# An expert layer of 46 chunks: a lead of 24 gate products, the ups run later in couples, and multiplies of 528 columns on VectorE

## The chip, the cores and the metric

The kernel runs on the 8 NeuronCores of one Trainium2 chip. Each core computes one quarter of one of two sequences and works alone. The metric is the time on the device in microseconds (us) of the slowest of the eight cores. The engines are TensorE (PE, with its weight loads as PEld), VectorE (DVE), ScalarE (ACT), GpSimd (POOL) and SyncE (SP), which issues the DMAs.

## The reference, cut to what matters

Two layers are computed for 2 x 1024 tokens of 128 features. The change touches the second half of the first layer, a mixture of experts with two shared experts, all of hidden size 88:

```python
scores = sigmoid(x @ gate_w.T)                 # 64 experts, 8 groups
# the best 4 groups, in them the best 8 experts, weights normalised, times 2.5
rw = zeros((T, 64)).at[rows, topk_idx].add(topk_w)
def _mlp(x, gw, uw, dw):
    return silu(x @ gw.T) * (x @ uw.T) @ dw.T
expert_out = vmap(lambda g, u, d: _mlp(x, g, u, d))(Wg, Wu, Wd)
out = einsum('eth,te->th', expert_out, rw) + _mlp(x, Sg, Su, Sd)
```

Before it stand a layer norm and an attention over segments of 64 tokens, behind it a mixer with two directions and a block-sparse feed-forward; "the attention stage" and "the tail" below are these two.

## The kernel before, in words

**One core's work.** A core holds a window of 264 tokens (its 256 and 4 at each side). The program is written by hand, engine by engine, with counted semaphores: no scheduler moves anything, and each engine runs its own list in order. All experts are computed for all tokens. Their hidden units are cut into 46 chunks of 128: 2 shared ones, and 44 that belong to four teams of 16 experts with 11 chunks each (`TEAM_CHUNKS`).

**A chunk.** `gate_up` makes the gate product and the up product. Each is three float32r matmuls of 128x128 by 264 columns (`three_parts`, L2778 to L2780), since weights and tokens are split in a rounded high part and a rest. The gate goes to one of two PSUM banks of `g_ps`, the up to one of two of `u_ps`. ScalarE takes the gate through Silu into `SG` (L2871). VectorE multiplies it with the up straight from PSUM into `TP` (L2988), and multiplies `TP` with the routing weights of the chunk's team in `rb_ps` (L2982). `down` is one float32 matmul, two instructions in the trace (L3020), that adds the chunk to `acc`. `spread` fills `rb_ps` for a team: three matmuls, six in the trace (L3011).

**The lead.** The routing weights are found by some 30 short VectorE operations (L2935 to L2975), and they end late. So the first `LEAD` = 12 chunks do without VectorE: ScalarE copies the up out of PSUM as well (L2867), and GpSimd multiplies (L2886). Then TensorE does the two shared downs, spreads team 0, and from chunk 12 on it runs the gate and the up of chunk c and the down of chunk c - 12. The last 12 downs stand alone at the end.

**The split weights.** ScalarE rounds a chunk's gate and up (L2235 in the attention stage, L2862 later), GpSimd makes the rest (L2175, L2880), for a ring of 14 slots. The first 14 are made in the attention stage. In the expert stage chunk c + 2 is rounded behind the Silu of chunk c, from c = 12 on, and GpSimd stands ready for it only behind its 12 multiplies.

**The loads.** A chunk's gate, up and down lie side by side in `wm`. 18 chunks come in four DMAs in the attention stage, 28 in two DMAs that SyncE issues as the expert stage begins (L2841).

**Behind the last down** GpSimd has prepared constants of the tail (`gpsimd_last`, L2896), and the tail runs as a chain through all engines.

## Time and profile before

| what | value |
|---|---|
| time, median of 3 runs | 204.87 us (203.87 to 205.21) |
| span of the profiled execution, slowest core (core 4) | 202.0 us; all cores 193.0 to 202.0 |
| its own time | not on the page; its span is 2.87 us under the median |
| PE busy | 178.9 us (89%) |
| DVE, ACT, POOL busy | 100.6, 91.7, 82.9 us |
| expert stage of core 4, first gate matmul to the sum over the experts | 97.18 to 158.49 us |

The times are those of the whole launch, the span runs from the first to the last instruction of a core. Busy shares are means over stages with different limits, so the rows are read for the expert stage by itself. Matmuls are pipelined: a row of 0.28 us is followed by the next one 0.12 us later, so what counts is the distance between starts.

### The profile page before, as it was taken

To read this page: it belongs to the slowest core of one execution; us is meant where nothing else is said; L and a number is where in the kernel's file an instruction comes from. 1 tells how busy PE (TensorE), PEld (TensorE's weight loads), DVE (VectorE), ACT (ScalarE), POOL (GpSimd) and SP (SyncE) were. 2 spreads that over 40 slices of the span, in tenths; PEclk is the share of its full clock that TensorE was granted. 3 is DMA by queue.
4 is the path that set the end of the run, shared out by engine and by line. 5 is a ranking of instruction groups with operands and counts; after the bars stand their busy time and mean duration, and the time that the engine had idled before them with its cause. 6 is when DMAs were issued, how large, how long until landed. Compare 5 with 4: busy or idle time off the path is not lost.

```text
span 202.0 us, 3695 instructions; the slowest of 8 cores (193.0 to 202.0 us)
## 1 busy us (share of the span) xinstructions
PE 178.9 (89%) x1279; PEld 145.0 (72%) x1282; DVE 100.6 (50%) x355; ACT 91.7 (45%) x235; POOL 82.9 (41%) x133
## 2 busy tenths in 40 slices
PE   7779899999959899787899999999999899989950
PEld 3453677678758698675789799999997668877730
DVE  0211689689952325403891656656659236232520
ACT  4323211477744324616776555555543157532210
POOL 0000548777999121203286786656669100000000
PEclk9965755699995555969999999999999955975797
DMA  4999999200000000005997000000000000000000
GB/s 92 250 306 180 429 275 280 62 3 2 5 0 3 0 0 5 0 0 182 305 301 304 2 3 0 0 5 0 0 3 2 0 0 0 0 5 0 0 26 10
DMA packets 6087, 15.36 MB, mean 76 GB/s; under 512 B 2656, under 2 KB 4080, under 8 KB 5552
## 3 DMA queue, kind: packets, MB, share of 16 engines
q1 hardware_dynamic: 5776, 15.01, 25.3%
q8 instruction: 11, 0.18, 0.4%
q10 hardware_dynamic: 288, 0.07, 0.2%
q14 instruction: 12, 0.10, 0.2%
HBM read 14.95 MB, written 0.13 MB: 75 GB/s over the span
## 4 chain that ended last, share of the span: by engine, by line
PE 44%; ACT 3%; DVE 2%; issue 2%; POOL 0%; DVEq 0%; ACTq 0%
PE own_acc L3020 10%; PE own_g_ps L2778 3%; PE own_g_ps L2780 3%; PE own_g_ps L2779 3%; PE own_u_ps L2779 2%; PE own_u_ps L2778 2%; PE own_u_ps L2780 2%; PE own_u_ps L2481 2%; PE own_rb_ps L3011 1%; PE own_rb_ps L2481 1%; PE own_rb_ps L2544 1%; PE own_acc L2511 1%; PE own_rb_ps L2506 1%; PE own_g_ps L2481 1%; PE own_g_ps L2529 1%
## 5 line engine op out<-in xcount | busy, mean ns | idle before, releaser
L2871 ACT ACTIVATE own_SG<-own_g_ps 128x264 f32<-128x264 f32 x46 | 18.0, 390 | 19.7 <-PE own_g_ps L2780 19.6
L2880 POOL TENSOR_TENSOR own_eWL<-own_W_late,own_eWH 128x256 fp32r<-128x256 f32 x28 | 20.6, 736 | 12.8 <-ACT own_eWH L2862 12.8
L2988 DVE TENSOR_TENSOR own_TP<-own_SG,own_u_ps 128x264 f32<-128x264 f32 x34 | 14.6, 429 | 20.1 <-ACT own_SG L2871 20.1
L2778 PE MATMUL own_g_ps<-own_Hh,own_eWH 128*128 128x264 f32 x46 | 19.5, 423 | 1.7 <-ACT own_SG L2871 0.6
L2028 PEld LDWEIGHTS own_qk_bank<-own_wU,own_wqk 128*128 128x128 f32 x96 | 16.1, 250 | 6.4 <-issue 4.9
L2028 PE MATMUL own_qk_bank<-own_wU,own_wqk 128*128 128x128 f32 (+1 forms) x96 | 18.2, 339 | 1.2 <-DVE own_S L2103 0.8
L2982 DVE TENSOR_TENSOR own_TP<-own_TP,own_rb_ps 128x264 f32<-128x264 f32 x44 | 17.7, 423 | 0.0
L2221 ACT ACTIVATE own_PR<-own_s_bank,own_NM 128x80 f32<-128x80 f32 x48 | 11.7, 325 | 11.9 <-DVE own_NM L2118 11.9
L2175 POOL TENSOR_TENSOR own_eWL<-own_eW,own_eWH 128x256 fp32r<-128x256 f32 x14 | 9.8, 724 | 15.8 <-ACT own_eWH L2235 15.8
L3020 PE MATMUL own_acc<-own_TP,own_W_late 128*128 128x264 f32 x56 | 15.4, 389 | 0.5 <-DVE own_TP L2982 0.5
L2149 POOL TENSOR_TENSOR own_S<-own_S,own_cs 128x256 f32<-128x256 f32 x16 | 13.7, 855 | 4.8 <-DVE own_S L2103 4.8
L2102 DVE TENSOR_TENSOR own_T<-own_qk_bank,own_cs 128x256 f32<-128x256 f32 (+1 forms) x24 | 9.1, 378 | 9.0 <-PE own_qk_bank L2028 8.7
L2193 ACT ACTIVATE own_PT<-own_pt_bank 80x512 f32<-80x512 f32 x12 | 7.0, 592 | 13.8 <-PE own_pt_bank L2005 13.7
L2780 PE MATMUL own_u_ps<-own_Hl,own_eWH 128*128 128x264 f32 x46 | 13.1, 285 | 0.0
L2778 PE MATMUL own_u_ps<-own_Hh,own_eWH 128*128 128x264 f32 x46 | 13.1, 285 | 0.0
L2779 PE MATMUL own_u_ps<-own_Hh,own_eWL 128*128 128x264 f32 x46 | 13.1, 285 | 0.0
L2780 PE MATMUL own_g_ps<-own_Hl,own_eWH 128*128 128x264 f32 x46 | 13.1, 284 | 0.0
L2779 PE MATMUL own_g_ps<-own_Hh,own_eWL 128*128 128x264 f32 x46 | 13.1, 284 | 0.0
L1993 PE MATMUL own_s_bank<-own_K,own_Q 64*64 64x80 f32 (+1 forms) x192 | 12.8, 295 | 0.0
L1993 PEld LDWEIGHTS own_s_bank<-own_K,own_Q 64*64 64x64 f32 (+1 forms) x192 | 10.0, 154 | 3.4 <-issue 2.9
L2886 POOL TENSOR_TENSOR own_TP<-own_SG,own_TP 128x264 f32<-128x264 f32 x12 | 9.0, 754 | 7.6 <-ACT own_SG L2871 7.6
L2778 PEld LDWEIGHTS own_g_ps<-own_Hh,own_eWH 128*128 128x128 f32 x46 | 8.7, 189 | 4.2 <-issue 2.0
(314 smaller groups left out, 405.7 us busy)
## 6 DMA issues: line engine op xcount, KB each, us to landing
own_W_late<-in_wm SPq DMA_DIRECT2D x1, 3840.0 KB, 20.2
own_eW<-in_wm SPq DMA_DIRECT2D x2, 768.0 KB, 9.5
own_eW<-in_wm SPq DMA_DIRECT2D x1, 1536.0 KB, 15.0
own_W_late<-in_wm SPq DMA_DIRECT2D x1, 1536.0 KB, 8.6
own_wqk<-in_wqk SPq DMA_DIRECT2D x1, 1024.0 KB, 8.3
own_wc<-in_cws SPq DMA_DIRECT2D x1, 768.0 KB, 15.4
own_wv<-in_wv SPq DMA_DIRECT2D x1, 512.0 KB, 10.0
own_wo<-in_wo SPq DMA_DIRECT2D x1, 512.0 KB, 10.2
```

Of the source, the lines that this page charges most:

```text
L1993: mm = nc.tensor.matmul(s_bank[SEG * s:SEG * s + rows(n), u % 2, j * KEYS:(j + 1) * KEYS], Q[DH * odd:DH * (odd + 1), par, QG * hh + j, ro ...
L2028: mm = nc.tensor.matmul(qk_bank[:, i % 2, h, 0:width(n, i)], a.wqk[:, 2 * i + h, :], queries(n, w.U) if is_query(i) else tokens(n), start= ...
L2149: nc.gpsimd.tensor_tensor(S[:, i % TURNS, :, at], S[:, i % TURNS, :, at], turn_at(n, i, 1), ALU.mult).then_inc(s_sin, 1)
L2221: ins = nc.scalar.activation(PR[:, u % 4, j, :], s_bank[:, u % 2, j * KEYS:(j + 1) * KEYS], ACT.Exp, scale=DH ** -0.5, bias=NM[:, u % 2, j ...
L2778: nc.tensor.matmul(out, high, moving_high, start=start, stop=False, skip_group_check=True)
L2779: nc.tensor.matmul(out, low, moving_high, start=False, stop=False, skip_group_check=True)
L2780: return nc.tensor.matmul(out, high, moving_low, start=False, stop=stop, skip_group_check=True)
L2871: nc.scalar.activation(SG[:, c % SGS, :], g_ps[:, c % GATES, :], ACT.Silu).then_inc(s_silu, 1)
L2880: nc.gpsimd.tensor_tensor(e.WL[:, c % SPLIT_SLOTS, :, :], loaded(c, slice(0, 2)), e.WH[:, c % SPLIT_SLOTS, :, :], ALU.subtract).then_inc(e ...
L2982: nc.vector.tensor_tensor(TP[:, k % RING, :], TP[:, k % RING, :], rb_ps[:, team(k) % 2, 0:n], ALU.mult).then_inc(s_hh, 1)
L2988: nc.vector.tensor_tensor(TP[:, c % RING, :], SG[:, c % SGS, :], u_ps[:, c % UPS, :], ALU.mult).then_inc(s_late, 1)
L3020: nc.tensor.matmul(acc[:, 0:n], loaded(c, 2), TP[:, c % RING, :], start=c == 0, stop=c == CHUNKS - 1, skip_group_check=True).then_inc(s_do ...
```

## The change: what it does, and the diff

**The lead** is now the gates of 24 chunks (the shared ones and teams 0 and 1) and nothing else: gate, ScalarE's Silu, and a slot of `SG` for each. The four banks of `g_ps` and `u_ps` take turns. There are no copies of ups and no multiplies on GpSimd. Then TensorE waits for all 24 Silus, since ups use two of the banks.

**The couples.** 22 couples follow. Couple i is the chunk 2 + i, whose gate is done, and the chunk 24 + i of teams 2 and 3, whose gate is run now. TensorE runs gate(24 + i), up(2 + i), up(24 + i), and then the two downs of couple i - 2. `silu_times_up` multiplies both Silus with both ups in one instruction of 2 x 264 = 528 columns, `times_routing` both products with the two banks of `rb_ps`. Both ups of the next couple wait for the multiply (`s_tp`), which reads both banks. The bank of team 1 and that of team 3 are spread together at couple 12, behind `times_routing` of couple 10. The two last couples' downs end the stage.

**The split** goes by couples of matrices instead of chunks (again 46 of 256 columns, ring of 14), three of them in the lead, then for four couples ahead. GpSimd makes the routing weights of team 2, then of 1 and 3, between them. **The weights** in `wm` lie in the order of use: 48 matrices in three early DMAs (54 in four before), 90 in two late ones (84 before).

In the tail, `XBC` and `HR` lie in the memory of `SG`; its instructions and waits are the same.

```diff
-LEAD = 12
-SPLIT_AHEAD = 2
-SPLIT_SLOTS = LEAD + SPLIT_AHEAD
-EARLY_LOADS, LATE_LOADS = (2, 4, 4, 8), (8, CHUNKS - 26)
+COUPLES = 2 * TEAM_CHUNKS
+LEAD = SHARED_CHUNKS + COUPLES
+HEAD, GROUP = LEAD + 2 * SHARED_CHUNKS, 10
+SPLITS = LEAD // 2 + 1 + 3 * COUPLES // 2
+SPLIT_SLOTS = 14
+EARLY_LOADS, LATE_LOADS = (8, HEAD - 8, 2 * GROUP), (3 * GROUP, 6 * GROUP)
+AHEAD, LAG, SG_AHEAD, TP_RING = 4, 2, 4, 4
...
@@ scalar
+            split = SPLIT_SLOTS
             for c in range(CHUNKS):
-                if c < LEAD:
-                    act.wait_ge(s_u, c + 1)
-                    nc.scalar.activation(TP[:, c, :], u_ps[:, c % UPS, :], ACT.Copy).then_inc(s_uc, 1)
+                i = c - LEAD
                 act.wait_ge(s_g, c + 1)
...
-                nc.scalar.activation(SG[:, c % SGS, :], g_ps[:, c % GATES, :], ACT.Silu).then_inc(s_silu, 1)
-                if SPLIT_SLOTS <= c + SPLIT_AHEAD < CHUNKS:
-                    round_weights(c + SPLIT_AHEAD)
+                if i >= SHARED_CHUNKS:
+                    act.wait_ge(s_tp, max(1, i - 2))
+                nc.scalar.activation(SG[:, silu_slot(c), :], gate_bank(c), ACT.Silu).then_inc(s_silu, 1)
+                until = SPLIT_SLOTS + c // 6 if i < 0 else LEAD // 2 + 1 + 3 * (i + AHEAD) // 2
+                while split < min(until, SPLITS):
+                    round_weights(split)
+                    split += 1
@@ gpsimd
-            for c in range(LEAD):
-                pool.wait_ge(s_silu, c + 1)
-                nc.gpsimd.tensor_tensor(TP[:, c, :], SG[:, c % SGS, :], TP[:, c, :], ALU.mult).then_inc(s_early, 1)
+            for j in range(SPLIT_SLOTS, SPLITS):
+                if j == SPLIT_SLOTS + 3:
                     pool.wait_ge(s_route, 1)
-                    expand(nc.gpsimd, k).then_inc(s_wide, 1)
+                    expand(nc.gpsimd, 2).then_inc(s_wide, 1)
+                if j == SPLIT_SLOTS + 6:
+                    expand(nc.gpsimd, 1).then_inc(s_wide, 1)
+                    expand(nc.gpsimd, 3).then_inc(s_wide, 1)
+                rest_of_weights(j)
@@ vector
+            def silu_times_up(i):
+                slots = SG[:, 2:4, :] if i < 0 else SG[:, i:i + SG_AHEAD + 1:SG_AHEAD, :]
+                dve.wait_ge(s_u, SHARED_CHUNKS + 2 * i + 2)
+                dve.wait_ge(s_silu, SHARED_CHUNKS if i < 0 else LEAD + i + 1)
+                if i + 1 >= TP_RING:
+                    dve.wait_ge(s_down, 2 * (i + 1 - TP_RING) + 2)
+                nc.vector.tensor_tensor(TP[:, (i + 1) % TP_RING, :, :], slots, u_ps[:, :, :], ALU.mult).then_inc(s_tp, 1)
+
+            def times_routing(i):
+                dve.wait_ge(s_tp, i + 2)
+                dve.wait_ge(s_spread, 2 if i < TEAM_CHUNKS else 4)
+                at = TP[:, (i + 1) % TP_RING, :, :]
+                nc.vector.tensor_tensor(at, at, rb_ps[:, :, 0:n], ALU.mult).then_inc(s_hh, 1)
+
+            silu_times_up(-1)
+            for i in range(COUPLES - 1):
+                silu_times_up(i)
+                if i >= 1:
+                    times_routing(i - 1)
+            times_routing(COUPLES - 2)
+            silu_times_up(COUPLES - 1)
+            times_routing(COUPLES - 1)
@@ tensor
             for c in range(LEAD):
-                gate_up(c)
+                gate(c)
+            pe.wait_ge(s_silu, LEAD)
             for c in range(SHARED_CHUNKS):
-                down(c)
-            spread(0)
...
+                up(c, c, -1)
+            gate(LEAD)
+            spread(0, (s_route, 1))
+            for i in range(COUPLES):
+                if i > 0:
+                    gate(LEAD + i)
+                if i == TEAM_CHUNKS + 1:
+                    pe.wait_ge(s_wide, 3)
+                    spread(1, (s_hh, TEAM_CHUNKS))
+                    spread(3, (s_hh, TEAM_CHUNKS))
+                up(SHARED_CHUNKS + i, 1, i)
+                up(LEAD + i, 0, i)
+                if i == 0:
+                    spread(2, (s_wide, 1))
+                    pe.wait_ge(s_tp, 1)
+                    for c in range(SHARED_CHUNKS):
+                        down(c, 0, c, first=c == 0)
+                if i >= LAG:
+                    down_couple(i - LAG)
+            for i in range(COUPLES - LAG, COUPLES):
+                down_couple(i)
```

How the instructions stand: ScalarE at the start of the lead, before. The names are the tiles above, in brackets stand the semaphores that a row waits for.

```order
L2867 ACTIVATE own_TP<-own_u_ps 128x264 [waits own_r_u]
L2871 ACTIVATE own_SG<-own_g_ps 128x264 [waits own_r_g]
L2867 ACTIVATE own_TP<-own_u_ps 128x264 [waits own_r_u]
L2871 ACTIVATE own_SG<-own_g_ps 128x264 [waits own_r_early,own_r_g]
```

The same place now; the up's banks hold gates.

```order
L2904 ACTIVATE own_SG<-own_g_ps 128x264 [waits own_r_g] x2
L2904 ACTIVATE own_SG<-own_u_ps 128x264 [waits own_r_g] x2
L2904 ACTIVATE own_SG<-own_g_ps 128x264 [waits own_r_g] x2
L2904 ACTIVATE own_SG<-own_u_ps 128x264 [waits own_r_g]
L2896 ACTIVATE own_eWH<-own_eW 128x256 [waits own_r_g,own_e_w2]
```

The copies are gone, and a rounding of weights stands in the lead. Next, TensorE from one chunk to the next before (a stretch that repeats 32 times):

```order
L2778 MATMUL own_g_ps<-own_Hh,own_eWH 128x264 [waits own_r_silu,own_e_wl]
L2779 MATMUL own_g_ps<-own_Hh,own_eWL 128x264
L2780 MATMUL own_g_ps<-own_Hl,own_eWH 128x264
L2778 MATMUL own_u_ps<-own_Hh,own_eWH 128x264 [waits own_r_late]
L2779 MATMUL own_u_ps<-own_Hh,own_eWL 128x264
L2780 MATMUL own_u_ps<-own_Hl,own_eWH 128x264
L3020 MATMUL own_acc<-own_TP,own_eW 128x264 [waits own_r_hh]
```

And TensorE now, one couple (the first row is its gate, `own_r_tp` is the wide multiply of the couple before):

```order
L2801 MATMUL own_g_ps<-own_Hh,own_eWH 128x264 [waits own_e_wl,own_r_silu]
L2802 MATMUL own_g_ps<-own_Hh,own_eWL 128x264
L2803 MATMUL own_g_ps<-own_Hl,own_eWH 128x264
L2801 MATMUL own_u_ps<-own_Hh,own_eWH 128x264 [waits own_e_wl,own_r_tp]
L2802 MATMUL own_u_ps<-own_Hh,own_eWL 128x264
L2803 MATMUL own_u_ps<-own_Hl,own_eWH 128x264
L2801 MATMUL own_u_ps<-own_Hh,own_eWH 128x264 [waits own_e_wl,own_r_tp]
L2802 MATMUL own_u_ps<-own_Hh,own_eWL 128x264
L2803 MATMUL own_u_ps<-own_Hl,own_eWH 128x264
L3063 MATMUL own_acc<-own_TP,own_eW 128x264 [waits own_r_hh]
L3063 MATMUL own_acc<-own_TP,own_eW 128x264
```

Two ups now wait for one multiply, and two downs for one routing multiply. VectorE at the first couples now:

```order
L3018 TENSOR_TENSOR own_TP<-own_SG,own_u_ps 128x528 [waits own_r_silu,own_r_u] x3
L3024 TENSOR_TENSOR own_TP<-own_TP,own_rb_ps 128x528 [waits own_r_spread,own_r_tp]
L3018 TENSOR_TENSOR own_TP<-own_SG,own_u_ps 128x528 [waits own_r_silu,own_r_u]
L3024 TENSOR_TENSOR own_TP<-own_TP,own_rb_ps 128x528 [waits own_r_spread,own_r_tp]
L3018 TENSOR_TENSOR own_TP<-own_SG,own_u_ps 128x528 [waits own_r_down,own_r_silu,own_r_u]
```

45 multiplies of 528 columns stand where 78 of 264 did.

## Rows read from the trace of the kernel before

**Rows 1.** Cores: span and granted TensorE clock.

```profile
core 2: 195.7 us, clock 0.866
core 4: 202.0 us, clock 0.825
core 7: 200.1 us, clock 0.828
```

**Rows 2.** Stretches of core 4: busy time of PE, PEld, DVE, ACT, POOL, clock, DMA.

```profile
97.18:108.40 11.22, 10.17 (x72) 9.25 (x73) 8.89 (x36) 8.69 (x25) 7.47 (x10) 1.00 0.99 308
112.09:151.76 39.67, 39.67 (x272) 37.41 (x273) 24.22 (x64) 21.42 (x62) 26.06 (x37) 1.00 0.01 2
158.49:202.00 43.51, 33.58 (x179) 26.40 (x181) 15.29 (x71) 15.07 (x30) 0.00 (x0) 0.74 0.02 5
```

**Rows 3.** The tail of core 2, the same columns.

```profile
158.80:195.70 36.90, 26.87 (x179) 20.63 (x181) 15.27 (x71) 14.84 (x30) 0.00 (x0) 0.94 0.02 6
```

**Rows 4.** Timeline at the start of the lead: start us, us, what.

```profile
98.63 0.28 PE L2780 MATMUL own_u_ps<-own_Hl,own_eWH 128*128 128x264 f32 x1
98.73 0.39 ACT L2867 ACTIVATE own_TP<-own_u_ps 128x264 f32<-128x264 f32 x1
99.02 0.39 ACT L2871 ACTIVATE own_SG<-own_g_ps 128x264 f32<-128x264 f32 x1
99.55 0.36 PE L2778 MATMUL own_g_ps<-own_Hh,own_eWH 128*128 128x264 f32 x1 [0.64 <-ACT own_SG L2871]
99.75 0.28 PE L2779 MATMUL own_g_ps<-own_Hh,own_eWL 128*128 128x264 f32 x1
```

**Rows 5.** Timeline, TensorE behind the lead.

```profile
108.40 1.05 PE L3020 MATMUL own_acc<-own_TP,own_eW 128*128 128x264 f32 x4
109.29 0.80 PE L3011 MATMUL own_rb_ps<-ident,own_RX 88*128 88x88 f32 x6
109.88 0.37 PE L2778 MATMUL own_g_ps<-own_Hh,own_eWH 128*128 128x264 f32 x1
111.31 0.28 PE L2780 MATMUL own_u_ps<-own_Hl,own_eWH 128*128 128x264 f32 x1
112.09 0.39 PE L2778 MATMUL own_g_ps<-own_Hh,own_eWH 128*128 128x264 f32 x1 [0.50 <-POOL own_eWL L2880]
```

**Rows 6.** Timeline, one late chunk: gate's last matmul, Silu, multiply.

```profile
148.90 0.28 PE L2780 MATMUL own_g_ps<-own_Hl,own_eWH 128*128 128x264 f32 x1
149.22 0.39 ACT L2871 ACTIVATE own_SG<-own_g_ps 128x264 f32<-128x264 f32 x1 [0.47 <-PE own_g_ps L2780]
149.64 0.43 DVE L2988 TENSOR_TENSOR own_TP<-own_SG,own_u_ps 128x264 f32<-128x264 f32 x1 [0.40 <-ACT own_SG L2871]
149.99 0.42 DVE L2982 TENSOR_TENSOR own_TP<-own_TP,own_rb_ps 128x264 f32<-128x264 f32 x1
```

**Rows 7.** Timeline, the end of the stage.

```profile
151.99 0.39 PE L3020 MATMUL own_acc<-own_TP,own_W_late 128*128 128x264 f32 x1
152.37 0.76 DVE L2982 TENSOR_TENSOR own_TP<-own_TP,own_rb_ps 128x264 f32<-128x264 f32 x2
152.84 0.49 PE L3020 MATMUL own_acc<-own_TP,own_W_late 128*128 128x264 f32 x1 [0.46 <-DVE own_TP L2982]
```

**Rows 8.** Groups of VectorE by shape: x count, busy us, mean ns, idle before.

```profile
L1891 DVE TENSOR_TENSOR own_w0XN<-own_w0D,own_w0r_ps 128x384 f32<-128x384 f32 x1 | 0.6, 553 | 0.7 <-PE own_w0r_ps L1850 0.7
L2834 DVE TENSOR_TENSOR own_RX<-own_SF,own_WR 88x384 f32<-88x384 f32 x1 | 0.9, 906 | 0.0
```

**Rows 9.** Timeline, the last routing operation and GpSimd's last work.

```profile
105.96 0.91 DVE L2834 TENSOR_TENSOR own_RX<-own_SF,own_WR 88x384 f32<-88x384 f32 x1
153.44 3.88 POOL L2896 TENSOR_TENSOR own_wc<-own_wc,own_wx 128x384 f32<-128x384 f32 x4
165.97 0.98 PE L2466 MATMUL own_small_ps<-own_wdt,own_wU 128*128 128x4 f32 x4
```

**Rows 10.** The page: the DMA issues of the late weights.

```profile
own_W_late<-in_wm SPq DMA_DIRECT2D x1, 3840.0 KB, 20.2
```

More of the change, by code:

```diff
@@ L2352, in window_prepared, with window_tail @@
     return z
-def window_tail(nc, g, w, m, f, z, banks, sb, sem, out):
+def window_tail(nc, g, w, m, f, z, banks, spare, sb, sem, out):
     n, TS, CH = OWN, OTILES, HID1 // P
@@ L2744, with expert_matrices, split_source @@
 PER_EXPERT = P // TEAM
-GATES, UPS = 2, 2
-SPREAD_AT = tuple(SHARED_CHUNKS + k * TEAM_CHUNKS + 4 for k in range(TEAMS - 1))
+COUPLES = 2 * TEAM_CHUNKS
[5 more added lines that the diff above has]
+AHEAD, LAG, SG_AHEAD, TP_RING = 4, 2, 4, 4
+def expert_matrices():
+    gate, up, down = range(3)
+    order = [(gate, c) for c in range(LEAD)]
+    order += [(up, c) for c in range(SHARED_CHUNKS)] + [(down, c) for c in range(SHARED_CHUNKS)]
+    for i in range(0, COUPLES, 2):
+        a, b = SHARED_CHUNKS + i, LEAD + i
+        order += [(up, a), (up, a + 1), (gate, b), (up, b), (gate, b + 1), (up, b + 1)]
+        order += [(down, a), (down, b), (down, a + 1), (down, b + 1)]
+    return order
+def split_source(j):
+    lead = LEAD // 2 + 1
+    return 2 * j if j < lead else HEAD + GROUP * ((j - lead) // 3) + 2 * ((j - lead) % 3)
 def window_expert_loads(d, e, W, sizes, first):
@@ L2752, in window_expert_loads @@
     start = at
-    for k, chunks in enumerate(sizes):
-        loads.append((W[:, at - start:at - start + chunks, :, :], d["wm"][:, at:at + chunks, :, :], e.s_w[first + k]))
-        at += chunks
+    for k, matrices in enumerate(sizes):
+        loads.append((W[:, at - start:at - start + matrices, :], d["wm"][:, at:at + matrices, :], e.s_w[first + k]))
+        at += matrices
     return loads
@@ L2764, in window_moe_buffers @@
     e = Shared()
[L2765 removed]
+    e.W = sb("eW", [P, sum(EARLY_LOADS), P])
     e.WH, e.WL = sb("eWH", [P, SPLIT_SLOTS, 2, P], F32R), sb("eWL", [P, SPLIT_SLOTS, 2, P], F32R)
@@ L2770, in window_moe_buffers @@
     small = [(e.gate[:, :], d["gateT"], e.s_small), (e.gbias[:, :], d["gbias"], e.s_small)]
-    e.load_of = [k for k, chunks in enumerate(EARLY_LOADS + LATE_LOADS) for _ in range(chunks)]
+    e.load_of = [k for k, matrices in enumerate(EARLY_LOADS + LATE_LOADS) for _ in range(matrices)]
     e.loads = window_expert_loads(d, e, e.W, EARLY_LOADS, 0)
@@ L3003, in spread, with product @@
-            def spread(k):
-                if k == 0:
-                    pe.wait_ge(s_route, 1)
-                else:
-                    pe.wait_ge(s_wide, k)
-                    if k >= 2:
-                        pe.wait_ge(s_hh, (k - 1) * TEAM_CHUNKS)
+            def product(out, which, c):
+                j, k = split_of[place[which, c]]
+                pe.wait_ge(e.s_wl, j + 1)
+                slot = j % SPLIT_SLOTS
+                return three_parts(nc, out, e.WH[:, slot, k, :], e.WL[:, slot, k, :], Hh[:, :], Hl[:, :], True, True)
@@ L3010, in spread, with gate, up @@
+            def gate(c):
+                if c >= 4:
+                    pe.wait_ge(s_silu, c - 4 + 1 if c < LEAD else c - 2 + 1)
+                product(gate_bank(c), 0, c).then_inc(s_g, 1)
+            def up(c, bank, i):
+                if i >= 0:
+                    pe.wait_ge(s_tp, i + 1)
+                product(u_ps[:, bank, :], 1, c).then_inc(s_u, 1)
+            def spread(k, ready):
+                pe.wait_ge(*ready)
                 for t in range(WTILES):
-                    mm = nc.tensor.matmul(rb_ps[:, k % 2, t * WT:(t + 1) * WT],
+                    mm = nc.tensor.matmul(rb_ps[:, 1 - k // 2, t * WT:(t + 1) * WT],
@@ L3012, in spread, with down @@
                                           RX[:, k, t, :], g.ident[0:WT, 0:WT], start=True, stop=True)
                 mm.then_inc(s_spread, 1)
-            def down(c):
-                if c < SHARED_CHUNKS:
-                    pe.wait_ge(*product_done(c))
-                else:
-                    pe.wait_ge(s_hh, c - SHARED_CHUNKS + 1)
-                nc.tensor.matmul(acc[:, 0:n], loaded(c, 2), TP[:, c % RING, :], start=c == 0, stop=c == CHUNKS - 1,
+            def down(c, slot, k, first=False, final=False):
+                nc.tensor.matmul(acc[:, 0:n], loaded(place[2, c], 1)[:, 0, :], TP[:, slot, k, :], start=first, stop=final,
@@ L3045, in _ @@
             for c in range(LEAD):
-                gate_up(c)
+                gate(c)
+            pe.wait_ge(s_silu, LEAD)
             for c in range(SHARED_CHUNKS):
-                down(c)
-            spread(0)
-            for c in range(LEAD, CHUNKS + LEAD):
-                if c < CHUNKS:
-                    gate_up(c)
-                if c >= LEAD + SHARED_CHUNKS:
-                    down(c - LEAD)
-                if c - LEAD in SPREAD_AT:
-                    spread(SPREAD_AT.index(c - LEAD) + 1)
+                up(c, c, -1)
[19 more added lines that the diff above has]
+                down_couple(i)
             tail_tensor(pe)
@@ L3167, in layouts @@
     md = by_teams(a["L0_ffn_Wd"].transpose(0, 2, 1), a["L0_ffn_Sd"].T)
-    L["wm"] = np.stack([mg, mu, md], 2).transpose(1, 0, 2, 3)
+    L["wm"] = np.stack([(mg, mu, md)[which][c] for which, c in expert_matrices()], 1)
     L["w4"] = np.stack([wg, wu, wd, sel], 2).reshape(CHUNKS, P, 4 * P)
```

99 lines of the change are left out of this document (46 added, 53 removed).

## The prediction, made before the changed kernel ran

> **What bounds the kernel now.** I read the cores first: they work alone, the slowest is core 4 [rows 1], and all that follows is its trace. Then I cut its span at the expert stage [rows 2]. From 112.09 to 151.76 us TensorE is busy without a gap at full clock (1.00), while VectorE, ScalarE and GpSimd have 24, 21 and 26 of 39.7 us. So a faster VectorE is worth nothing there by itself: the stage can only lose the time in which TensorE stands. Its unit is the distance of two starts. Three matmuls of a product take 3 x 0.1225 us (0.37), as 99.75 stands 0.20 behind the first matmul after a wait, but the next ones 0.12 behind each other. A matmul behind a wait thus costs 0.08 more [rows 4].
>
> TensorE stands in three places. In the lead, 72 matmuls take 11.22 us where 72 x 0.1225 are 8.82: 2.40 us [rows 2]. Its first part is seen at 98.63: the matmul's slot ends at 98.75, and the next starts at 99.55, 0.14 us behind the end of the first Silu (99.02 + 0.39) [rows 4]. At 111.31 + 0.12 = 111.43 TensorE waits until 112.09 for the rest of split weights, since GpSimd could turn to them only behind its multiplies: 0.66, with the slow start 0.74 [rows 5]. At the end it has finished a down at 151.99 + 0.23 = 152.22 and waits until 152.84 for VectorE: 0.62 [rows 7]. Together 3.76 us, and this is nearly all that there is to win.
>
> **The lead.** Four gates go out at once: 12 x 0.1225 from 97.18 is 98.65. ScalarE's first operation starts at 98.73 behind its table load, in both kernels, and ends at 99.12; TensorE gets the bank 0.14 later, at 99.26. It has stood 0.61, with the slow start 0.69. ScalarE's operations start 0.29 apart although each lasts 0.39 [rows 4], so it keeps ahead of a gate per 0.37, and with four banks a single rounding in between (three in the lead) does not reach TensorE. The 20 other gates take 60 x 0.1225 = 7.35, to 106.69. Then TensorE waits for the last Silu, as the ups need its bank. A Silu starts 0.32 behind the start of its gate's last matmul [rows 6], which is 0.20 behind the end of its slot; it lasts 0.39 and TensorE needs 0.14: 0.73, with the slow start 0.81. The new lead stands 1.50 us where the old one stood 2.40: **0.90 won**. ScalarE loses 12 copies and GpSimd 12 multiplies, both off the path otherwise.
>
> **The split weights.** Splits 14 to 16 are rounded in the lead with GpSimd idle, so the wait at 112.09 goes: **0.74 won**. What is late next? Team 2's routing weights are expanded by GpSimd once VectorE has ended the routing at 105.96 + 0.91 = 106.87 [rows 9]; the spread of team 0 needs that at about 108.6 (107.42 and three products), the spread of team 2 at about 110. Nothing is late. Per couple GpSimd has 1.5 splits of 0.74 (1.1 us) in 2.0. The late weights are issued at the start of the stage; the big DMA takes 20.2 us now and lands at 112 [rows 10]. Its share of the two late DMAs grows from 84 to 90 matrices, so about 113.5; the second is first needed about couple 7, near 124. The early part has 48 matrices for 54, and its roundings come long behind the landing: nothing.
>
> **The wide multiply.** No row shows 528 columns. The nearest are 264 at 0.43 [rows 6] and 384, also with one operand in PSUM, at 0.553 [rows 8]: 1.03 ns for each further column, thus 0.70 for 528. The next operation can start 0.08 before the row ends (149.64 + 0.43 against 149.99) [rows 6], so it holds VectorE 0.62. The lower bound is two at the old distance less nothing, 0.62; the upper is the slowest row per column, 88x384 at 906 ns [rows 8], scaled to 1.25. I take 0.70: that row has both operands in SBUF and a broadcast in them, the 384 row has neither. VectorE then needs 1.24 of a couple's 2.0 us.
>
> **The couples.** TensorE has 9 x 0.1225 + 2 x 0.445 = 1.99 us of work in one (two downs are 109.29 - 108.40 = 0.89 [rows 5]). From the end of both ups to the next up there is now a chain: 0.20 until VectorE starts, 0.70, and 0.05 back (the one that starts at 152.37 lasts 0.42, and TensorE goes on at 152.84) [rows 7]: 0.95. In its cover lie two downs and a gate, 0.89 + 0.37 = 1.26. It holds with 0.31 to spare. Two places lack the cover. Couple 2 has no downs in front of it, only the gate: 0.95 - 0.37 = 0.58, with the slow start **0.66 lost**. At couple 12 the two spreads wait for the routing multiply of couple 10, which stands behind the wide one: 0.20 + 0.62 + 0.70 + 0.05 - 1.26 = 0.31, **0.39 lost** with the slow start. While TensorE waits there, the two ups, the downs and all else of its list wait behind it, and so ScalarE and VectorE.
>
> A rule bears on this. The rows show VectorE reading a bank and TensorE coming back to the same bank only a chunk later. The Trainium skill, page "PSUM — Partial Sum Buffer", section "PSUM bank collisions raise a hardware error", says that two engines must not touch one bank at a time and that the guard belongs on the bank. By it a multiply over two banks locks both for its whole length, and it speaks against this change: with one multiply for each bank the first up could come back some 0.27 us earlier in these two places. It agrees with the two losses and adds none.
>
> **The end.** The last routing multiply ends 0.20 + 0.62 + 0.70 = 1.52 behind the last up, and the downs of couples 19 and 20 take 1.78: no wait, **0.62 won**.
>
> **The downs.** In the long stretch 39.67 us hold 32 chunks of 0.735, 3 spreads of 0.59 (109.88 - 109.29 [rows 5]) and 31 downs: (39.67 - 23.52 - 1.77) / 31 = 0.464 each, but a pair costs 0.445 each. If the difference is the change from one kind of matmul to the other, pairs save up to 44 x 0.019 = 0.8; if it is noise of the starts, nothing. I take **0.3**.
>
> **The sum.** 0.90 + 0.74 + 0.62 - 0.66 - 0.39 + 0.3 = 1.5 us. The profiled span becomes 202.0 - 1.5 = 200.5, and as its span lies 2.87 under the median of 204.87, the time becomes **203.4 us**. The stage (97.18 to 158.49) would be 59.8 us instead of 61.3. Behind it GpSimd must be ready: the constants that it makes behind its last split are done at 153.44 + 3.88 = 157.3, and TensorE asks for the last of them at 165.97 [rows 9], 8.6 us later. The last split now comes behind couple 18, some 2 us nearer to the stage's end, which leaves over 6 us. The tail has the same instructions.
>
> **Rivals.** *The terms are larger.* If pairs save the whole 0.8 and half of the 1.05 newly lost is hidden (VectorE starting earlier than 0.20), the gain is 2.5 and more: 202.3. For it speaks that the row ends of matmuls are modelled; against it, that TensorE's starts in the rows are not. Chance 0.17.
>
> *ScalarE bounds the lead.* If Silus on four banks kept the distance 0.39 of their length, 24 and three roundings of 0.41 would take 10.6 from 98.73, to 109.3, and TensorE would go on at 109.5 instead of 107.4: 2.1 lost, 205.5. The starts 0.29 apart speak against it. 0.05.
>
> *The wide multiply is slow,* and this is the slower case. It decides where two of them fill a couple: above 0.08 + 1.99 / 2 = 1.08 us each. At the 1.25 of the 88x384 row a couple takes 2 x 1.17 = 2.34, 0.35 more, 20 times 7.0 us; with the 1.5 won and the larger waits this is near 210.5. Against it: the multiplies with an operand in PSUM last 0.42 to 0.43 beside a busy GpSimd too [rows 6]. The Trainium skill, page "GPSIMD Engine Reference", section "Specifications", says that GpSimd shares VectorE's SBUF interfaces and that VectorE suffers if it reads two inputs from SBUF; the wide ones read one, and by that page they stay at the short length. 0.07.
>
> *The tail's clock decides.* The tail takes 43.5 us on core 4 at a clock of 0.74 [rows 2], but 36.9 on core 2 at 0.94 [rows 3]. The stage's end moves, and with it where the tail's pauses fall. If core 4's kind of tail becomes rarer, core 7's span stands for the time [rows 1]: 1.9 less, with the 1.5 it is 201.5 (0.13). As much the other way is 205.3 (0.08). With eight cores, of which some have such a tail, the slowest one should mostly have it in both kernels.
>
> **How the numbers follow.** About 1% (2 us) is what a measurement of this kernel can tell from no change. Forecast 0.50, ScalarE 0.05 and the slower clock 0.08 lie within it: 0.63. Larger terms and the faster clock: 0.30 faster by over 1%. The slow multiply: 0.07. The range from 201.3 to 205.6 takes in all but the slow multiply and the outer parts of the others.
>
> **What would show it.** In the new trace: gates 0.37 apart from 99.3 to 106.7; the first up near 107.4; no wait for the split weights; wide multiplies of 0.70; TensorE's waits at couples 2 and 12 and none in the others; the last 4 downs without a wait. I am wrong if every couple shows a wait of TensorE for VectorE, if the multiply is over 1.0 us, or if a split comes late behind the expansions.

## The result and the profile after

The changed kernel took **211.18 us** (median; 210.42 to 212.69), the kernel before beside it 204.62 us (203.87 to 205.21): ratio 1.037, 95% interval 1.030 to 1.043. It is slower by 3.7%, where 203.4 us was predicted. The ratio is taken over the two executions in which neither die lags the other, 211.8 and 212.69 us; the medians of all four give 1.032. The profiled execution of it took 211.8 us.

I first look at the cores: spans and mean granted clock of TensorE in that execution, where the kernel before had [rows 1].

```profile
core 0: 196.5 us, clock 0.883
core 1: 196.7 us, clock 0.832
core 2: 209.3 us, clock 0.747
core 3: 207.1 us, clock 0.767
core 4: 208.1 us, clock 0.764
core 5: 205.3 us, clock 0.780
core 6: 194.1 us, clock 0.848
core 7: 195.5 us, clock 0.920
```

There are two kinds of core, over 8 us apart, and nothing between. Cores 2 to 5 have lower clocks than any core of the kernel before. The row of granted clock in 40 slices tells where. The first is core 2's; the second, from core 0, stays at full clock through the expert stage:

```profile
PEclk9855555799975555999988888888888855765886
```

```profile
PEclk9999985589997555696999999999999999975998
```

Core 2 cut into stretches (busy time of PE, PEld, DVE, ACT, POOL; then clock, DMA share, GB/s), its first gate being at 97.79 and the end of the stage at 165.09:

```profile
97.79:105.28 7.49, 7.20 (x57) 6.99 (x58) 6.71 (x35) 7.46 (x23) 1.74 (x2) 1.00 1.04 312
105.28:113.50 8.22, 7.74 (x53) 7.33 (x53) 1.97 (x4) 3.70 (x11) 2.95 (x4) 0.81 0.81 292
113.50:165.09 51.59, 51.14 (x286) 46.10 (x285) 28.40 (x44) 17.74 (x49) 27.52 (x40) 0.81 0.00 1
165.09:209.30 44.21, 35.56 (x181) 27.25 (x181) 15.37 (x71) 15.07 (x30) 0.00 (x0) 0.67 0.01 4
```

The clock falls from 1.00 to 0.81 in the middle of the lead, 7.5 us behind the first gate, before any multiply of 528 columns has run, and it never comes back to 1.00 in the stage. The tail runs at 0.81 and 0.50, where before it had 1.00 and 0.50 (mean 0.74 in [rows 2]). The fall is seen in the distance of two matmuls, too (start us, us):

```profile
104.75 0.28 PE L2802 MATMUL own_g_ps<-own_Hh,own_eWL 128*128 128x264 f32 x1
104.87 0.28 PE L2803 MATMUL own_g_ps<-own_Hl,own_eWH 128*128 128x264 f32 x1
...
105.38 0.31 PE L2801 MATMUL own_u_ps<-own_Hh,own_eWH 128*128 128x264 f32 x1
105.52 0.31 PE L2802 MATMUL own_u_ps<-own_Hh,own_eWL 128*128 128x264 f32 x1
105.65 0.31 PE L2803 MATMUL own_u_ps<-own_Hl,own_eWH 128*128 128x264 f32 x1
```

0.12 has become 0.135, and a couple takes 2.30 us on core 2 (downs start at 120.62 and 122.92), but 1.98 on core 0 (116.24 and 118.22 below). 22 couples are 7.0 of the 8.0 us by which core 2's stage (67.3) is longer than core 0's (59.3).

**The order itself does what was foretold.** On the four cores at full clock the stage is 59.3 to 59.4 us, where seven of eight cores had 61.3 before. The same rows on core 0, from the first gate (behind the first Silus, at the first up, at couple 2, at a plain couple, at couple 12, at the end):

```profile
101.16 0.39 PE L2801 MATMUL own_g_ps<-own_Hh,own_eWH 128*128 128x264 f32 x1 [0.28 <-ACT own_SG L2904]
...
109.18 0.39 PE L2801 MATMUL own_u_ps<-own_Hh,own_eWH 128*128 128x264 f32 x1 [0.48 <-ACT own_SG L2904]
...
110.21 0.70 DVE L3018 TENSOR_TENSOR own_TP<-own_SG,own_u_ps 128x528 f32<-128x528 f32 x1 [2.97 <-PE own_u_ps L2803]
...
114.69 0.28 PE L2803 MATMUL own_g_ps<-own_Hl,own_eWH 128*128 128x264 f32 x1
...
115.41 0.40 PE L2801 MATMUL own_u_ps<-own_Hh,own_eWH 128*128 128x264 f32 x1 [0.43 <-DVE own_TP L3018]
...
116.24 1.05 PE L3063 MATMUL own_acc<-own_TP,own_eW 128*128 128x264 f32 x4
...
118.22 1.05 PE L3063 MATMUL own_acc<-own_TP,own_eW 128*128 128x264 f32 x4
...
135.15 0.28 PE L2803 MATMUL own_g_ps<-own_Hl,own_eWH 128*128 128x264 f32 x1
...
135.69 1.54 PE L3058 MATMUL own_rb_ps<-ident,own_RX 88*128 88x88 f32 x12 [0.25 <-DVE own_TP L3024]
...
155.62 2.85 PE L3063 MATMUL own_acc<-own_TP,own_W_late 128*128 128x264 f32 x12
```

The lead takes 109.18 - 99.16 = 10.02 us; TensorE then waits for VectorE at couples 2 and 12 and at no other; the last six downs run without a pause. So the loss is nothing that waits: it is the clock, and in one execution four cores show the same program with it (spans of 205.3 to 209.3 us) and four without (194.1 to 196.7).

### The profile page after: what moved, and what is told of

It reads as the page before. It is cut to its first block, busy times and chain, and to the rows that moved or that the text cites. A ratio compares the mean times of both kernels' runs of the same rounds, so it can differ in the third digit from the quotient of the medians.

```text
span 209.3 us, 3627 instructions; the slowest of 8 cores (194.1 to 209.3 us)
## 1 busy us (share of the span) xinstructions
PE 190.2 (91%) x1282; PEld 154.2 (74%) x1282; DVE 99.6 (48%) x322; ACT 86.8 (41%) x223; POOL 73.7 (35%) x121
## 4 chain that ended last, share of the span: by engine, by line
PE 45%; ACT 5%; DVE 2%; issue 1%; DVEq 0%
PE own_acc L3063 12%; PE own_u_ps L2801 3%; ACT own_SG L2904 3%; PE own_u_ps L2803 3%; PE own_u_ps L2802 3%; PE own_u_ps L2485 2%; PE own_rb_ps L3058 2%; PE own_g_ps L2802 1%; PE own_g_ps L2803 1%; PE own_g_ps L2801 1%; PE own_rb_ps L2485 1%; PE own_rb_ps L2548 1%; PE own_g_ps L2485 1%; PE own_acc L2515 1%; PE own_rb_ps L2510 1%
## 5 line engine op out<-in xcount | busy, mean ns | idle before, releaser
L3018 DVE TENSOR_TENSOR own_TP<-own_SG,own_u_ps 128x528 f32<-128x528 f32 x23 | 16.2, 704 | 27.6 <-PE own_u_ps L2803 27.6
L2904 ACT ACTIVATE own_SG<-own_g_ps 128x264 f32<-128x264 f32 x34 | 13.0, 393 | 36.0 <-PE own_g_ps L2803 35.9
L3063 PE MATMUL own_acc<-own_TP,own_W_late 128*128 128x264 f32 x72 | 22.2, 444 | 0.0
L2801 PE MATMUL own_u_ps<-own_Hh,own_eWH 128*128 128x264 f32 x58 | 18.0, 310 | 0.9 <-ACT own_SG L2904 0.5
L2802 PE MATMUL own_u_ps<-own_Hh,own_eWL 128*128 128x264 f32 x58 | 17.6, 303 | 0.0
L3063 PEld LDWEIGHTS own_acc<-own_TP,own_W_late 128*128 128x128 f32 x72 | 14.6, 221 | 1.9
L2801 PE MATMUL own_g_ps<-own_Hh,own_eWH 128*128 128x264 f32 x34 | 15.1, 444 | 0.5 <-ACT own_SG L2904 0.3
L3024 DVE TENSOR_TENSOR own_TP<-own_TP,own_rb_ps 128x528 f32<-128x528 f32 x22 | 15.3, 697 | 0.0
L2801 PEld LDWEIGHTS own_u_ps<-own_Hh,own_eWH 128*128 128x128 f32 x58 | 12.4, 214 | 1.3 <-ACT own_SG L2904 0.7
L2802 PEld LDWEIGHTS own_u_ps<-own_Hh,own_eWL 128*128 128x128 f32 x58 | 12.4, 214 | 0.0
L2803 PEld LDWEIGHTS own_u_ps<-own_Hl,own_eWH 128*128 128x128 f32 x58 | 12.4, 214 | 0.0
```

Source lines behind the costliest of these rows:

```text
L2801: nc.tensor.matmul(out, high, moving_high, start=start, stop=False, skip_group_check=True)
L2802: nc.tensor.matmul(out, low, moving_high, start=False, stop=False, skip_group_check=True)
L2803: return nc.tensor.matmul(out, high, moving_low, start=False, stop=stop, skip_group_check=True)
L2904: nc.scalar.activation(SG[:, silu_slot(c), :], gate_bank(c), ACT.Silu).then_inc(s_silu, 1)
L3018: nc.vector.tensor_tensor(TP[:, (i + 1) % TP_RING, :, :], slots, u_ps[:, :, :], ALU.mult).then_inc(s_tp, 1)
L3024: nc.vector.tensor_tensor(at, at, rb_ps[:, :, 0:n], ALU.mult).then_inc(s_hh, 1)
```

## The experiments

Each group of kernels ran on one chip with its own runs of the kernel before; medians are over all executions of a kernel. Two things are read in each: the stage in the profiled execution (first gate to the sum into wX), and the lowest mean clock of a core in every execution. In 83 executions of the kernel before beside these sets no core was under 0.804. I call a core *fallen* where it is under 0.78 over its whole span. The limit was chosen after the runs, and three of the expectations below count at 0.80, so the table at the end has both. A short fall hardly moves that mean and needs a profile to be seen.

The theories after the result: **A**, the unbroken run of float32r products in the new lead brings the low clock; **B**, the density of the whole stage does, or the wide multiply; **C**, the late weights' DMAs, which now run beside a busier lead; **D**, it came with that chip or moment. What the expectations call the first set are the runs of the result above, the second is group 2.

**Group 1: four ways to lighten the lead.** `pause6` makes TensorE wait for ScalarE three times, `fill2` puts ten bf16 matmuls on zeros between the gates (the expectation of `fill4` says eleven; the trace shows ten), `zerolead` multiplies zeros in the 24 gates, `latedma` issues the late weights behind the lead.

```diff
 for c in range(LEAD):
+    if c in (6, 12, 18): pe.wait_ge(s_silu, c)                  # pause6
+    if c >= 4 and c % 2 == 0: fill(nc, g, acc[:, :], 1)         # fill2
     gate(c)
-    three_parts(nc, out, ..., Hh[:, :], Hl[:, :], True, True)
+    three_parts(nc, out, ..., Hz[:, :], Hz[:, :], True, True)   # zerolead, gates of the lead
+sp.wait_ge(s_g, LEAD)                                           # latedma, ahead of SP's late loads
```

> The changed kernel with three pauses: TensorE waits for all Silus so far before gates 6, 12 and 18 of the lead. Each costs about 0.20 + 0.39 + 0.14 + 0.08 = 0.81 us less what the banks hid, together up to 2.4 us, so the lead is as thin as in the kernel before. Theory A (an unbroken stretch of float32r products in the lead makes the chip lower the granted clock to 0.81): clock 1.00 through the stage on all cores, stage 61.7 us, time 205 us. Theory C (the clock falls for the transfer of the late weights) and theory D (it falls through the couples or by chance of the run): cores at 0.81 as before, stage near 69 us on them, time 213 us.

> The changed kernel with ten matmuls of zeros (bf16, 512 columns, 0.22 us each) between the gates 4, 6, ... 22 of the lead: TensorE stays as busy, but 2.2 us of it switch no data. Theory A (what counts is the work done, current, not the busy time): clock 1.00, stage about 61.5 us, time 205 us. Theory B (what counts is that TensorE is busy without a gap): the clock falls to 0.81 as in the changed kernel, stage 69.5 us on such cores, time 213 us.

> The changed kernel with the tokens of the 24 lead gates replaced by zeros (the gates come out zero, so the output leaves out the first 24 chunks); instructions, lengths and waits are the same. Theory A: the clock is 1.00 through the lead; if the couples alone do not lower it, through the stage, 59.3 us, and the time is 203 us. Theory B (busy time) and C (transfers): the clock falls at 105 us of the trace as in the changed kernel, 211 us.

> The changed kernel with the two DMAs of the late weights issued only when all 24 lead gates are done. The first lands 10 us later, near 119 us, and is needed at about couple 3 to 4 (117 us), so TensorE may wait 1 to 3 us there. Theory C (current or contention of the transfers together with the lead lowers the clock): 1.00 in the lead, time 204 to 206 us. Theories A and B: the clock falls in the lead all the same, 211 to 214 us.

Measured, the kernel before being at 204.94: `pause6` 204.71 (ratio 0.999, 0.993 to 1.005), `fill2` 204.85 (1.003, 0.999 to 1.007), `zerolead` 201.74 (0.983, 0.969 to 0.997; it leaves out what 24 chunks add), `latedma` 203.83 (0.993, 0.988 to 0.999). No core fell in any. That can't be read as four cures, as the unchanged kernel wasn't in the group. Two things stand. Stages of 61.6 and 61.5 us, as before the change, give the time of before. And `latedma` makes the stage longer: ScalarE waits for the weights, and it takes up to 63.6 us (core 2):

```profile
ACT own_eWH L2897 <- DMA own_W_late<-in_wm: 4.6, 2, 4.2
```

**Group 2: the changed kernel again, on another chip.** `after_again` is unchanged, `pause6_again` the control. `narrow` writes each wide multiply as two of 264 columns, and `pause12` keeps one pause.

```diff
-    nc.vector.tensor_tensor(TP[:, slot, :, :], slots, u_ps[:, :, :], ALU.mult).then_inc(s_tp, 1)
+    nc.vector.tensor_tensor(TP[:, slot, 0, :], slots[:, 0, :], u_ps[:, 0, :], ALU.mult)
+    nc.vector.tensor_tensor(TP[:, slot, 1, :], slots[:, 1, :], u_ps[:, 1, :], ALU.mult).then_inc(s_tp, 1)
     # narrow; the multiply by rb_ps alike
+    if c == 12: pe.wait_ge(s_silu, c)                           # pause12
```

> The changed kernel as it is, beside the two other kernels of this set. Theory A (the unbroken lead of float32r products brings the lower clock, wherever it runs): 210 to 212.5 again, cores with 0.81 granted through their expert stage (67 us of stage), the others 59.4. Theory D (the 0.81 came from that one occasion: chip, temperature, chance): about 203.4 to 204.5, no core at 0.81, every stage 59 to 60 us.

> The two multiplies of 528 columns are each written as two of 264 again (nothing else changes). Theory A and D: the lead is the same, so the clock is that of the unchanged kernel; on cores at the full clock the stage grows by little, since VectorE then needs 4 x 0.35 = 1.4 us of a couple's 2.0 in place of 1.24, and the chain at couples 2 and 12 gets 0.1 to 0.2 longer: 0 to 0.5 us over the unchanged kernel. Rival B (the wide multiply is what brings the low clock or the loss): back to 204 or below, with the low clock gone.

> One pause alone: ahead of gate 12 TensorE waits until ScalarE has done all Silus so far (about 0.8 us). Theory A (length of the unbroken run of matmuls): the low clock is rarer or gone, 204.5 if gone; if the load of the whole stage counts it comes back and the time is 210 to 213. Theory D: 0.8 us more than the unchanged kernel on cores at the full clock, the clock as there.

> The three pauses in the lead again (ahead of gates 6, 12 and 18), as the control beside the unchanged kernel on the same chip. Theory A: 204 to 205 and no 0.81, while the unchanged kernel beside it has 0.81 and over 210. Theory D: the clock of both is alike, and this one is 1.5 to 2.5 us slower than the unchanged one on its cores at the full clock.

Measured, before being at 204.64: `after_again` **200.71** (199.96, 200.18, 200.71, 202.06, and one of 215.84), `narrow` 202.92, `pause12` 201.09, `pause6_again` 204.68. The very kernel that was 3.7% slower is 1.9% faster here by the medians, except in one execution of five, in which cores 4 to 7 fell together (0.722, 0.714, 0.772, 0.771). Its profile has eight cores of the good kind, all with a stage of 59.3 or 59.4 at 1.00:

```profile
core 0: 195.7 us, clock 0.847
core 1: 195.0 us, clock 0.847
core 2: 194.6 us, clock 0.847
...
core 5: 193.3 us, clock 0.856
core 6: 197.8 us, clock 0.817
```

So the chip or the moment has a part (D), but so has the new order, as no core fell in the 83 executions of before. The wide multiply is not needed for a fall: `narrow` has one fallen core in each of two of five executions (0.778, 0.777). Its stage is 59.8 on all cores, 0.4 longer. In its profile the halves last 0.42 to 0.43 (busy us, mean ns, then idle before them), 0.85 for both against one of 0.70:

```profile
L3018 DVE TENSOR_TENSOR own_TP<-own_SG,own_u_ps 128x264 f32<-128x264 f32 x23 | 9.9, 429 | 17.8 <-PE own_u_ps L2803 17.8
L3019 DVE TENSOR_TENSOR own_TP<-own_SG,own_u_ps 128x264 f32<-128x264 f32 x23 | 9.7, 422 | 0.0
```

**Group 3: where a pause stands.** Beside the unchanged kernel and `pause12` again, `pause_couple4` puts a pause behind the lead and `pause12_short` halves the one in it.

```diff
+    if i == 4: pe.wait_ge(s_hh, 3)          # pause_couple4, ahead of the couple's gate
+    if c == 12: pe.wait_ge(s_silu, c - 1)   # pause12_short
```

> The changed kernel as it is, a third time. So far cores of it were at 0.81 to 0.84 mean clock through the stage in 4 of 4 executions of the first set and in 1 of 5 of the second, on another chip. Theory A (the dense lead brings the low clock, how often is up to the chip): some of the executions above 205, with cores of mean clock under 0.80 and spans over 203; the rest 200 to 202. Theory D (that set alone had something wrong with it, whatever the kernel): no such execution, all 200 to 202.

> The one pause ahead of gate 12 again, as control beside the unchanged kernel. It costs 0.7 us of stage (60.1 for 59.4). Theory A: none of its executions shows the low clock while the unchanged kernel does: 200.5 to 202. If it is chance or chip alone, the low clock comes as often as in the unchanged kernel.

> The same sort of pause, but behind the lead: ahead of couple 4 TensorE waits for the routing multiply of couple 2, about 0.7 us. The lead is as dense as in the changed kernel. Theory A (the fall comes in the lead, at 8 us): the low clock comes as often as in the unchanged kernel, since it falls before this pause is reached. Rival B (the density of the whole stage): as rare as with the pause at gate 12. On cores at the full clock 60.1 us of stage either way.

> Half the pause ahead of gate 12: TensorE waits for the Silu before the last one, about 0.4 us. Theory A: if any break helps, no low clock and 0.35 us less than with the whole pause, 200 to 201.5; if the break has to have a length, the low clock comes in part of the executions.

Measured, before being at 205.05: `after_third` **201.54** (0.985, 0.979 to 0.991), none of six fallen; `pause12_again` 201.99, but one execution of 215.74 with cores 0 and 1 at 0.733 and 0.740; `pause_couple4` 202.30, with a core at 0.796 and one at 0.795 in two of six executions; `pause12_short` 203.13 with one fallen core (0.779). One pause thus doesn't keep the fall away. It fell here with the pause and not without, which goes against A in its plain form, though one execution of seven against none of six is little.

**Group 4: three pauses in the lead or behind it.**

```diff
+    if i in (4, 10, 16): pe.wait_ge(s_hh, i - 1)   # pause_couples3
```

> The changed kernel a fourth time, as control of this set. 200 to 202 in executions in which the clock holds, over 205 in those in which it falls. Theory A' (a dense lead makes the fall possible, the chip and the moment decide): a share of fallen executions that differs from set to set, anything from none to all.

> Three pauses in the lead. Theory A': no fallen execution even where the unchanged kernel has them, 204.7. If the falls are chip or chance alone, they come here as often as in the unchanged kernel beside it.

> Three pauses behind the lead, ahead of couples 4, 10 and 16, some 0.7 us each: the stage is 61.4 to 61.6 as with the three pauses in the lead, but the lead is as dense as in the changed kernel. The moment of the tail decides: 204.5 to 205 in executions without a fall, 2.1 us of stage turned into 3 to 4 us of time. If the dense lead itself were what speeds the tail: 203.5 or less. On the fall, theory A': as often as in the unchanged kernel.

> The 24 gates of the lead multiply a moving tile of zeros (their chunks' share of the output is left out), in the same order. If what counts is the load that the data put on the engine: no fall even where the unchanged kernel has them, 200 to 202.5. If the order alone counts: falls as often as in the unchanged kernel.

Measured, before being at 204.25: `after_fourth` 204.51, `pause6_third` 204.52, `pause_couples3` 204.89, `zerolead_again` 201.60. The median of `after_fourth` hides two kinds of execution: four took 204.39 to 204.86, and the lowest mean clock of a core in them is 0.790 to 0.802; two took 200.26 and 200.59, and there it is 0.811 and 0.818. This group also caught short falls in the profiles. In `after_fourth` cores 0 to 5 fall to 0.81 between 6.7 and 9.2 us behind their first gate; the four cores of the first die are back at 1.00 some 15 us later, cores 4 and 5 after 4 to 5. Core 0 of it:

```profile
95.20:103.50 8.30, 7.99 (x63) 7.78 (x64) 7.27 (x36) 8.27 (x25) 1.72 (x2) 1.00 1.04 328
103.50:118.50 15.00, 14.13 (x89) 13.02 (x88) 5.71 (x9) 6.21 (x19) 7.74 (x11) 0.81 0.27 88
118.50:156.40 37.90, 37.58 (x244) 34.36 (x242) 24.11 (x38) 14.34 (x39) 22.77 (x34) 1.00 0.00 1
```

`pause_couples3` has it on cores 0 to 5, too; core 3 of it:

```profile
97.60:104.00 6.40, 6.12 (x48) 5.91 (x49) 5.78 (x32) 6.37 (x19) 0.90 (x2) 1.00 1.08 331
104.00:118.90 14.90, 14.03 (x91) 13.11 (x90) 6.03 (x12) 7.22 (x22) 7.95 (x11) 0.81 0.47 174
118.90:160.90 42.00, 40.26 (x256) 35.83 (x255) 25.28 (x40) 15.36 (x42) 23.33 (x35) 1.00 0.01 1
```

The fall comes ahead of the pauses there, so they can't prevent it. `pause6_third`, with as much time given away in the lead, has none. `zerolead_again` has one execution of 213.87 with two fallen cores (0.743 and 0.769). So real data in the lead are not needed for a fall; its couples had data. Where in the span it fell isn't known, as that execution has no profile.

**Group 5: a cheaper break.** Four single matmuls on zeros, ahead of gates 6, 10, 14 and 18.

```diff
+    if c in (6, 10, 14, 18): fill(nc, g, acc[:, :], 1)   # fill4
```

> The changed kernel a fifth time, as control. So far 7 of its 21 executions had a core whose mean clock over the whole span was under 0.80. 200 to 202 in executions in which the clock holds, 204 to 213 in the others; their share anything from none to all.

> Four single matmuls on zeros, ahead of gates 6, 10, 14 and 18 of the lead; eleven of them made the stage 61.5 us for 59.4 (0.19 each), so 60.1 to 60.2 here. If a short break in the run of float32r products is enough against the fall: no core under 0.80 and 201 to 202.5. If the sum of what is given up in the lead counts: falls as with the single pause (3 of 17 executions with a core under 0.80).

Measured, before being at 205.27: `after_fifth` **201.66** (0.986, 0.976 to 0.995), none of six fallen; `fill4` 202.55 (199.33 to 206.31), none of twelve under 0.78, one core at 0.797. `fill4` is faster than before here but not than the changed kernel (stage 60.3 for 59.3), and with no fall in the control its use is not shown.

**Falls behind the stage.** The profiles of `after_fifth` and `fill4` show 0.81 all the same, in the tail. Core 2 of `after_fifth`, whose stage ended at 156.5 us:

```profile
156.50:167.60 11.10, 9.78 (x74) 7.58 (x75) 6.22 (x28) 7.07 (x14) 0.00 (x0) 1.00 0.01 1
167.60:175.80 8.20, 7.34 (x54) 6.19 (x56) 3.53 (x21) 4.41 (x10) 0.00 (x0) 0.81 0.00 0
```

Read for all cores, seven profiles have this: `after_third`, `after_fifth`, `narrow`, `pause_couple4`, `pause12`, `pause12_again` and `fill4`, each 11.1 to 12.2 us behind the end of the stage. No DMA to speak of and no wide multiply runs there. The mean clock of such a core looks harmless, 0.841 for this one. In all ten profiles with 0.81 anywhere, the cores that have it come in pairs, 0 and 1, 2 and 3, 4 and 5, or 6 and 7. In the short falls of group 4 the cores of a pair are at 0.81 for the same time, 15.1 us or 4.7 to 4.9 us.

## What the runs say together

| kernels | executions | with a core under 0.78 | with a core under 0.80 | profiles with 0.81 in the stage | profiles with 0.81 in stage or tail |
|---|---|---|---|---|---|
| kernel before | 83 | 0 | 0 | 0 of 1 | 0 of 1 |
| unchanged, or pauses behind the lead, or `narrow` | 50 | 7 | 13 | 3 of 8 | 7 of 8 |
| one pause at gate 12 | 17 | 2 | 3 | 0 of 3 | 2 of 3 |
| zeros in the lead, or DMAs later | 23 | 1 | 2 | 0 of 3 | 0 of 3 |
| three pauses in the lead, or ten fills | 37 | 0 | 0 | 0 of 4 | 0 of 4 |
| four fills | 12 | 0 | 1 | 0 of 1 | 1 of 1 |

Of the unchanged kernel alone 5 of 27 have a core under 0.78, and 4 of these 5 are the runs of the result, where all four fell; no kernel with a broken lead ran beside those. In the groups alone the second row has 3 of 46 (9 of 46 at the limit of 0.80).

**Shown:** the loss of 3.7% is the granted clock of 0.81, from within the lead to the end; without a deep fall the same kernel is 1.4 to 1.9% faster than before in groups 2, 3 and 5, and in group 4 two executions of it took 200.3 and 200.6 us. **Shown, too:** neither the wide multiply nor the late weights are needed for 0.81. `narrow` has falls without the wide multiply, and the falls behind the stage come when the weights have long landed; in [rows 2] the transfers ran beside the old lead at 308 GB/s with the clock at 1.00. Whether the transfers help a fall in the lead is not shown: `zerolead` has them and fell in one of 13, but the unchanged kernel fell in only one of 23 beside the result. **Likely, not settled:** how densely TensorE works through lead and couples is what brings it. In the profiles the lead was dense in each kernel that fell in it, and the kernels with three pauses or ten fills in the lead have no 0.81 anywhere in four profiles and no core under 0.809 in 37 executions. But `pause_couples3`, with a stage as long at full clock (61.8 us) as with three pauses in the lead (61.6), has short falls, and falls with one pause and with zeros speak against the lead alone. **Open:** why all four executions of the result fell and 1 of 23 in the groups. Chip and moment were not told apart.

The Trainium skill, page "TensorE: Matmul & The Clock Gate", Part 1, states a peak-current limiter that grants 13/16 of the clock to the cores of a die once three of them run dense matmuls, and that this doesn't happen with operands of zeros. The 0.81 of the rows is that 13/16, and the profiles of group 4 show all four cores of a die with it in one execution. Against the page, the profile of the result has only two cores of each die fallen, that of `after_fifth` only cores 2 and 3, and the kernel before has TensorE busy without a gap for 39.7 us at 1.00 [rows 2]. On zeros no run decides, as the couples behind the lead of zeros had data.

**Where the extra gain came from.** In groups 2, 3 and 5 the time fell by 3.5 to 3.9 us, while the stage gave 1.9 or 2.0. The rest is in the tail. Some cores are at full clock from the start (their mean is 0.884 to 0.895, or over 0.91), and they enter the stage late, at about 99 us. In these cores the length of the tail goes by when the stage ends. Over all profiles the eight that ended it by 159.7 us have tails of 36.4 to 37.2 us, the six that ended it between 159.8 and 161.3 have 40.4 to 41.7 (one of them had a short fall in the stage), and two that ended it still later have 37.9 and 36.6. Core 6 of `pause6` ends its stage at 161.0 and has a tail of 41.7 us; core 7 of the changed kernel in the profile of the result entered it as late, ends it at 158.8 and has one of 36.7:

```profile
99.40:161.00 61.60, 58.67 (x392) 53.74 (x392) 36.60 (x81) 28.77 (x82) 32.02 (x46) 1.00 0.24 77
161.00:202.70 41.70, 31.89 (x179) 25.01 (x181) 15.30 (x71) 15.07 (x30) 0.00 (x0) 0.74 0.02 5
```

```profile
99.50:158.80 59.30, 57.83 (x392) 53.52 (x392) 37.08 (x81) 28.65 (x82) 32.21 (x46) 1.00 0.24 81
158.80:195.50 36.70, 26.95 (x181) 20.49 (x181) 15.31 (x71) 14.86 (x30) 0.00 (x0) 0.90 0.02 5
```

Cores with a mean clock of 0.884 to 0.895, of spans mostly over 202, are 52 of 664 in the kernel before, and they set the span of the slowest core in 30 of its 83 executions; the changed kernel has none among 216 cores. It has nine over 0.91 instead, of 195.3 to 196.5 us; the kernel before has one. The pauses are the test of it: `pause6_again` gives back 2.2 us of stage and 4.0 us of time beside the unchanged kernel of group 2 (204.68 for 200.71), and such cores are there again, at 0.888. `pause_couples3` was meant to show the same with the new lead, and has the time of before (204.89), but it can't be read so: cores 0 to 5 of its profile have short falls, and the unchanged kernel beside it took 204.51.

## Why the prediction was wrong

**The step that failed** is the last of the sum: "The profiled span becomes 202.0 - 1.5 = 200.5". It prices every matmul of the new stage at the old distance of 0.1225 and the tail at its old clock. "From 112.09 to 151.76 us TensorE is busy without a gap at full clock" was true of before. The sum carried that clock over to a denser lead and denser couples, and no term or rival priced a lower one in the stage. On four cores it cost 8 us of stage, and 211.18 is outside the range up to 205.6. The slower case had been given 0.07 and to the wrong mechanism, the multiply.

Its own terms, on the cores at full clock:

- *The lead, 0.90 won:* 10.02 us against 11.22 are 1.20. ScalarE's Silus let TensorE go on 0.3 us sooner than worked out.
- *The split weights, 0.74, and the end, 0.62:* both waits are gone.
- *The wide multiply, 0.70:* 0.70. Right, and the rival "slow" at 1.25 fell. The lower bound of 0.62 was misread: two at the old distance of 0.35 are 0.70, and 0.62 is how long the wide one holds VectorE.
- *Couple 2, 0.66 lost:* the slot of 114.69 ends at 114.81, the up starts at 115.41; with the slow start 0.7. Right.
- *Couple 12, 0.39 lost:* 135.27 to 135.69, 0.42, with its slow start 0.5. Right in kind.
- *The downs, 0.3 won:* 0.3 was too small. With a stage of 59.35 for 61.3, 1.95 is left to explain, and the others sum to 1.20 + 0.74 + 0.62 - 0.7 - 0.5 = 1.36, so about 0.6, near the 0.8 named as the upper end. This is a remainder and not measured by itself.
- *ScalarE bounds the lead:* no; the gates kept their distance.
- *The tail's clock decides, 201.5:* in groups 2, 3 and 5 this rival had the time (200.7 to 201.7). It had been given 0.13. Its reason is right in kind, as the tail's stretches of clock fell otherwise, but not in which cores: it named core 4's kind, a tail of 43.5 us at 0.74, and `after_third` still has tails of 42.2 to 43.1 us on five cores. What became rarer are the late cores named above.
- *The rule on PSUM banks:* both losses came as it agrees with. That a multiply for each bank would bring the first up back 0.27 us earlier was not tested: `narrow` has two multiplies, but both ups still wait for the second one, so its stage (0.4 us longer) shows the cost of the second start without the gain of the earlier bank.

## What to carry to other kernels

A sum of waits says what an order costs at a given clock, and a change that fills TensorE's pauses may also change what clock it gets. Price the stage at both, and hold the profile's clock to be a possible result of the pauses that you mean to remove. One set of runs on one chip can miss or catch such a clock: the same kernel was 3.7% slower, equal and 1.9% faster in different ones, so run it on several before a verdict, read the cores one by one, and look at the lowest clock behind a median: two kinds of execution can hide in it. An improvement that pays only at the end of a stage can be doubled or lost by where the next stage's clock stretches fall.
